# Graph network on one core: the last stage scores a whole unit first, then transposes, projects and aggregates

## The chip, the cores and the metric

The kernel runs on one core of a Trainium2 chip. A core has TensorE (matrix products, PE in the rows), VectorE (DVE), ScalarE (ACT), GpSimd (POOL) and the queue of SyncE (SP) that issues the transfers. The metric is the device time of one execution in microseconds (us).

## The reference

Input are 32 graphs of 256 nodes with 256 features each, and their adjacency matrices. A first network of three layers (attention by scores of source and target, aggregation, layer norms, a feed-forward part of width 1024) is followed by the second network, which is what the change touches:

```python
h = jnp.maximum(_layernorm(x, axis=-1), 0.0)
Wh = jnp.einsum('bnf,fo->bno', h, W)
e = (Wh @ a1)[:, :, None] + (Wh @ a2)[:, None, :]
e = jnp.where(e > 0, e, 0.2 * e)
e = jnp.where(adj > 0, e, NEG_INF)
attention = softmax(e, axis=2)
kth = top_k(attention, 16)[0][:, :, -1:]
attention = jnp.where(attention < kth, 0.0, attention)
x = x + elu(jnp.einsum('bij,bjo->bio', attention, Wh))
```

## The kernel before

All engines run programs written by hand, in the order of the code, and wait for each other by counting semaphores (`wait_ge(semaphore, count)`); `wait_alone` is such a wait with an empty instruction behind it. Nothing reorders the work. Two graphs make a unit: 512 nodes, as 4 tiles of 128 nodes by 256. There are 16 units (GROUPS). The three layers take 48 unit steps; the state of all units stays on the chip. Products in float32 are made of three matmuls each, since every operand is split into a high and a low part (`_hi`, copied by ScalarE, and `_lo`, the difference, by VectorE), in `split_product` (L823 to L825).

The last stage, the second network, has one step for each of its 16 units; `final_steps` calls each engine's `final_step(k, p)` with k from 0 to 15 and p = k % 2. The work of a unit:

- ScalarE normalises it (`final_norm`, L615), TensorE transposes it (`transpose_h`, L867) into half of z_ps, ScalarE and VectorE split it (`h_hi` L658, `h_low` L1196) into ht_hi and ht_lo.
- TensorE multiplies it with W (`project`, into y_ps; split by L746 and L1362 into parts of gt_hi and gt_lo) and computes the scores into s_ps (`final_scores`: for each graph the mask times -9e15, L980, and the target's part, then the source's part tile by tile, `source_part`). Scores are computed from h and W a, so projection is not needed for them.
- ScalarE and VectorE make the leaky logits in prob (L774, L1369). VectorE finds the 8 largest (L1376), negates the largest (`neg_max`, L1379), replaces the 8 (L1384), finds the next 8 (L1392) and keeps the weights at or above the 16th (L1401). ScalarE makes the exponentials (L639), which need `neg_max`.
- TensorE transposes the weights (`transpose_prob`, L846) into the other half of z_ps, these are split (L649, L1167), and it aggregates them with the projected features (`aggregate`) into z_ps again, over the transposed weights.
- ScalarE makes both parts of elu: relu of the negated and scaled sum (L757, `neg_inv`, which VectorE makes at L1451), relu of the scaled sum (L761), and the exponential of the first (L765). GpSimd adds the two to the state (L582, L585). Its next instruction is the mask of a later unit from the adjacency (L577, int32 to bfloat16). SyncE stores the unit and loads the adjacency of another.

TensorE's step before: projection of unit k+1; scores of k+1 but for the last two tiles' source part; weights of k transposed; h of k+2 transposed; the rest of the scores of k+1; aggregation of k. ScalarE's `elu_parts(k-1)` stands ahead of its split of the weights of k, since the transposes overwrite the sums that it reads.

## Time and profile before

| | |
|---|---|
| median of 3 runs | 1666.32 us (1665.7 to 1668.3) |
| the profiled execution | 1664.76 us, span 1663.0 us, mean granted clock 0.984 |
| TensorE busy | 1577.4 us (95%) |
| VectorE, ScalarE, GpSimd busy | 1365.2 (82%), 1229.9 (74%), 882.6 us (53%) |
| chain that ended last | PE 73%, DVE 14%, ACT 7%, issue 3%, POOL 1% |

The shares are averages over the whole span; the last stage is its last 260 us or so. A row of a timeline gives the start from the span's start, the duration, engine, line, operation and tiles; neighbours of one kind are merged (x4), and their duration is then from the first's start to the last's end. What stands in brackets is the idle time before it and what ended it. A "granted clock" of 1.00 is TensorE's 2.4 GHz, 0.50 is 1.2 GHz.

### The profile page before, as it was taken

The numbers are of one execution on the slowest core, as the hardware profiler recorded it, in microseconds if no ns is written. First come the engines' busy times: TensorE is split into PE (matmuls) and PEld (weight loads), VectorE is DVE, ScalarE is ACT, GpSimd is POOL, SyncE is SP. The second block draws the span as 40 slices with busy tenths as digits, with TensorE's granted clock in tenths as the row PEclk, the third lists the DMA queues.
The fourth block names the chain that finished last, engine by engine and source line by source line (L and its number), as shares of the span: only waits on it lengthen the run. The fifth ranks groups of instructions, "written<-read, shape, count | busy, mean of one in ns | idle before, by whom it ended". The sixth has DMA issues, their size and how long they took to land.

```text
span 1663.0 us, 35626 instructions
## 1 busy us (share of the span) xinstructions
PE 1577.4 (95%) x10736; PEld 1452.5 (87%) x10752; DVE 1365.2 (82%) x4027; ACT 1229.9 (74%) x2441; POOL 882.6 (53%) x728
## 2 busy tenths in 40 slices
PE   3699999999999999999999999999999999999994
PEld 3699999999999999999999989898989898888884
DVE  6689898989887878788888788888888875887774
ACT  2687878787877777777777777777777764787784
POOL 2355555555554545454545356666666666445544
PEclk9799999999999999999999999999999999999997
DMA  5210101010101000000000110101010101122111
GB/s 177 90 63 32 63 32 63 32 63 6 46 7 39 6 13 6 13 6 13 6 13 6 58 45 19 38 19 38 19 38 19 38 14 51 52 76 74 64 52 51
DMA packets 54505, 64.75 MB, mean 39 GB/s; under 512 B 2624, under 2 KB 47168, under 8 KB 54336
## 3 DMA queue, kind: packets, MB, share of 16 engines
q1 hardware_dynamic: 54464, 64.25, 11.8%
q8 instruction: 20, 0.33, 0.1%
q14 instruction: 21, 0.17, 0.0%
HBM read 51.66 MB, written 12.58 MB: 39 GB/s over the span
## 4 chain that ended last, share of the span: by engine, by line
PE 73%; DVE 14%; ACT 7%; issue 3%; POOL 1%; DVEq 1%; ACTq 0%; DMA 0%; POOLq 0%; SPq 0%
PE y_ps L825 11%; PE y_ps L823 11%; PE y_ps L824 11%; PE z_ps L823 7%; PE z_ps L824 7%; PE z_ps L825 7%; PE s_ps L823 4%; PE z_ps L867 3%; PE s_ps L825 3%; PE s_ps L824 3%; DVE pt_lo L1167 2%; DVE stats L1037 2%; DVE relu_stats L1066 2%; ACT w_raw L639 2%; ACT vec L757 1%
## 5 line engine op out<-in xcount | busy, mean ns | idle before, releaser
L823 PE MATMUL y_ps<-w_hi,gt_hi 128*128 128x256 f32 x1536 | 439.5, 286 | 0.0
L824 PE MATMUL y_ps<-w_lo,gt_hi 128*128 128x256 f32 x1536 | 435.6, 284 | 0.0
L825 PE MATMUL y_ps<-w_hi,gt_lo 128*128 128x256 f32 x1536 | 435.4, 283 | 0.0
L672 ACT ACTIVATE z_ps<-z_ps,b_col 128x512 f32<-128x512 f32 x384 | 254.2, 662 | 169.8 <-PE z_ps L825 155.3
L823 PE MATMUL z_ps<-ht_hi,w_hi 128*128 128x512 f32 x768 | 305.1, 397 | 11.6 <-DVE ht_lo L1196 10.6
L824 PE MATMUL z_ps<-ht_lo,w_hi 128*128 128x512 f32 x768 | 300.7, 392 | 0.0
L825 PE MATMUL z_ps<-ht_hi,w_lo 128*128 128x512 f32 x768 | 299.6, 390 | 0.0
L824 PEld LDWEIGHTS y_ps<-w_lo,gt_hi 128*128 128x128 f32 x1536 | 295.6, 192 | 1.9
L823 PEld LDWEIGHTS y_ps<-w_hi,gt_hi 128*128 128x128 f32 x1536 | 295.6, 192 | 1.9
L825 PEld LDWEIGHTS y_ps<-w_hi,gt_lo 128*128 128x128 f32 x1536 | 295.5, 192 | 0.0
L488 POOL TENSOR_TENSOR h_bias<-h,vec 128x1024 f32 (+1 forms) x48 | 115.3, 2402 | 331.6 <-DVE neg_max L1159 281.2
L1202 DVE TENSOR_TENSOR gt_lo<-z_ps,gt_hi 128x512 fp32r<-128x512 f32 x384 | 259.1, 681 | 32.8 <-ACT gt_hi L675 31.3
L675 ACT ACTIVATE gt_hi<-z_ps 128x512 fp32r<-128x512 f32 x384 | 230.6, 601 | 12.1
L506 POOL TENSOR_TENSOR state<-state,vec 128x1024 f32 (+1 forms) x48 | 115.6, 2408 | 143.3 <-DVE state L1054 143.3
L823 PEld LDWEIGHTS z_ps<-ht_hi,w_hi 128*128 128x128 f32 x768 | 145.1, 189 | 38.2 <-DVE ht_lo L1196 11.0
L825 PEld LDWEIGHTS z_ps<-ht_hi,w_lo 128*128 128x128 f32 x768 | 144.5, 188 | 31.0
L824 PEld LDWEIGHTS z_ps<-ht_lo,w_hi 128*128 128x128 f32 x768 | 145.2, 189 | 24.8
L1105 DVE SCALAR_TENSOR_TENSOR g_raw<-state,vec 128x256 bf16<-128x256 f32 (+1 forms) x384 | 158.1, 458 | 4.4 <-ACT state L615 4.4
L1213 DVE TENSOR_TENSOR state<-y_ps,h_bias 128x512 f32 (+1 forms) x96 | 66.3, 690 | 107.1 <-PE y_ps L825 107.1
L664 ACT ACTIVATE h<-h,shift,rstd 128x256 f32<-128x256 f32 x192 | 99.8, 590 | 66.0 <-POOL shift L478 66.0
L493 POOL TENSOR_TENSOR h_bias<-h_bias,vec 128x1024 f32 (+2 forms) x48 | 115.1, 2398 | 31.9 <-DVE neg_max L1159 25.3
L639 ACT ACTIVATE prob<-prob,neg_max 128x256 f32<-128x256 f32 x192 | 95.4, 499 | 35.8 <-DVE neg_max L1159 35.8
(123 smaller groups left out, 3738.1 us busy)
## 6 DMA issues: line engine op xcount, KB each, us to landing
h_bias<-in_adj SPq DMA_DIRECT2D x19, 512.0 KB, 3.6
state<-in_x SPq DMA_DIRECT2D x16, 512.0 KB, 3.6
mask<-mask_store SPq DMA_DIRECT2D x32, 256.0 KB, 2.7
w_raw<-in_x SPq DMA_DIRECT2D x16, 512.0 KB, 3.5
out_x<-state SPq DMA_DIRECT2D x16, 512.0 KB, 3.0
w_raw<-in_adj SPq DMA_DIRECT2D x13, 512.0 KB, 4.4
w_raw<-in_w SPq DMA_DIRECT2D x12, 512.0 KB, 4.5
mask_store<-mask SPq DMA_DIRECT2D x16, 256.0 KB, 4.2
```

The lines of the kernel that those rows point to most:

```text
L488: nc.gpsimd.tensor_tensor(hb, h[:, :, :], row(l, "gamma1"), ALU.mult).then_inc(gamma1_done, 1)
L493: nc.gpsimd.tensor_tensor(hb, hb, row(l, "b2"), ALU.add).then_inc(h_bias_done, 1)
L506: nc.gpsimd.tensor_tensor(unit_state(t), unit_state(t), row(l, "gamma2"), ALU.mult).then_inc(gamma2_done, 1)
L639: ins = nc.scalar.activation(to[:, c, :], prob[:, c, :], ACT.Exp, bias=neg_max[:, c:c + 1], scale=scale, accum_out=row_sum[:, c:c + 1])
L664: ins = nc.scalar.activation(h[:, c, :], h[:, c, :], ACT.Identity, scale=rstd[:, c:c + 1], bias=shift1[:, c:c + 1])
L672: nc.scalar.activation(z_ps[:, f % RING, :], z_ps[:, f % RING, :], ACT.Gelu, bias=b1_col[:, bass.ds(l * FB + f, 1)]).then_inc(g_done, 1)
L675: nc.scalar.activation(gt_hi[:, f, :], z_ps[:, f % RING, :], ACT.Copy).then_inc(g_hi_done, 1)
L823: nc.tensor.matmul(out_ap, l_hi, r_hi, start=(first and n == 0), stop=False)
L824: nc.tensor.matmul(out_ap, l_hi, r_lo, start=False, stop=False)
L825: ins = nc.tensor.matmul(out_ap, l_lo, r_hi, start=False, stop=(last and n == len(pairs) - 1))
L1105: ins = nc.vector.scalar_tensor_tensor(products[:, c, s, :], rows(c), 1.0, w, ALU.mult, ALU.mult, accum_out=src_dst[:, s, c:c + 1])
L1202: nc.vector.tensor_tensor(gt_lo[:, f, :], z_ps[:, f % RING, :], gt_hi[:, f, :].bitcast(F32), ALU.subtract).then_inc(g_split, 1)
```

## The change

Only the last stage is changed.

- The logits have two tiles, taken in turn (`fprob`): prob, and the second half of w_raw, free by then. The transposed h has two homes (`fht_hi`, `fht_lo`): ht_hi and ht_lo, and two parts of gt_hi and gt_lo. So ScalarE may make logits of unit k+1 before the weights of unit k are kept, and h of k+2 may be split while h of k+1 is still read.
- TensorE's step becomes: all scores of k+1; weights of k transposed; h of k+2 transposed; projection of k+1; aggregation of k.
- ScalarE's step becomes: logits of k+1, split of the weights of k, split of h of k+2, norm of k+3, split of the projection of k+1, exponentials of k+1, exit of k. The exit reads the sums once (`scale_result`), four copies scaled by `row_inv`; Relu of the negated copy, Relu and Exp follow, each over all 1024 numbers (`elu_exp`). `neg_inv` is gone.
- VectorE's step becomes: logits of k+1, low part of the weights of k, reciprocal of k, low part of h of k+2, selection of k+1 (`select`), low part of the projection of k+1.
- GpSimd makes the mask of k+3 instead of k+2 in step k, and that of unit 2 ahead of the steps.

The core of the diff:

```diff
+        fht_hi = [ht_hi, gt_hi[:, 4:4 + KB, :]]
+        fht_lo = [ht_lo, gt_lo[:, 4:4 + KB, :]]
         elu_neg = vec[:, 1, 0:TILES, :]
-        elu_pos = vec[:, 2, 0:TILES, :]
+        scaled = vec[:, 2, 0:TILES, :]
...
+        weight, prob_1 = (w_raw[:, i, :].rearrange("p (c n) -> p c n", n=N) for i in range(2))
+        fprob = [prob[:, :, :], prob_1]
...
             def final_step(k, p):
...
                 wait_alone(pool, kept_done, k + 1)
                 if not (isinstance(k, int) and k == 0):
                     add_result(k - 1)
-                if not (isinstance(k, int) and k + 2 >= GROUPS):
-                    final_mask(k + 2, p, (k + 2) // 2)
+                if not (isinstance(k, int) and k + 3 >= GROUPS):
+                    final_mask(k + 3, 1 - p, (k + 3) // 2)
...
             relu_root(2 * GROUPS - 1)
+            final_mask(2, 0, 1)
             final_steps(pool, final_step)
...
-            def elu_parts(d):
+            def scale_result(d):
                 act.wait_ge(agg_done, UNITS + d + 1)
-                act.wait_ge(neg_inv_done, d + 1)
+                act.wait_ge(inv_done, UNITS + d + 1)
                 if not (isinstance(d, int) and d == 0):
                     act.wait_ge(out_ready, d)
                 for c in range(TILES):
-                    ins = nc.scalar.activation(elu_neg[:, c, :], agg_ps[:, c, :], ACT.Relu,
-                                               scale=neg_inv[:, c:c + 1])
-                ins.then_inc(neg_part, 1)
-                for c in range(TILES):
-                    ins = nc.scalar.activation(elu_pos[:, c, :], agg_ps[:, c, :], ACT.Relu,
+                    ins = nc.scalar.activation(scaled[:, c, :], agg_ps[:, c, :], ACT.Identity,
                                                scale=row_inv[:, c:c + 1])
                 ins.then_inc(agg_read, 1)
+
+            def elu_exp(d):
+
+                act.wait_ge(agg_read, d + 1)
+                nc.scalar.activation(elu_neg, scaled, ACT.Relu, scale=-1.0).then_inc(neg_part, 1)
+                nc.scalar.activation(scaled, scaled, ACT.Relu)
                 act.wait_ge(neg_part, d + 1)
                 nc.scalar.activation(elu_neg, elu_neg, ACT.Exp, scale=-1.0).then_inc(elu_done, 1)
...
+            def final_edges(d, p):
+
+                act.wait_ge(scores_done, UNITS + d + 1)
+                if not isinstance(d, int) or d >= 2:
+                    act.wait_ge(kept_done, d - 1)
+                elif d == 0:
+                    act.wait_ge(pt_done, UNITS)
                 else:
-                    act.wait_ge(kept_done, d)
-                nc.scalar.activation(prob[:, :, :], s_ps[:, :, :], ACT.Relu,
+                    act.wait_ge(x1_done, GROUPS)
+                nc.scalar.activation(fprob[p], s_ps[:, :, :], ACT.Relu,
                                      scale=1.0 - SLOPE).then_inc(edges_done, 1)
...
             def final_step(k, p):
...
+                if more:
+                    final_edges(k + 1, 1 - p)
+                transposed_hi(UNITS + k, pt_ps)
                 if two_more:
-                    final_norm(k + 2)
-                exps(UNITS + k, weight, 1.0)
+                    h_hi(k + 2, UNITS, fht_hi[p])
+                if three_more:
+                    final_norm(k + 3)
                 if more:
                     project_hi(k + 1, 1 - p)
-                if not (isinstance(k, int) and k == 0):
-                    elu_parts(k - 1)
-                transposed_hi(UNITS + k, pt_ps)
-                if two_more:
-                    act.wait_ge(scores_done, UNITS + k + 2)
-                    h_hi(k + 2, UNITS)
-                if more:
-                    final_edges(k + 1)
+                    act.wait_ge(inv_done, UNITS + k + 1)
+                    exps(UNITS + k + 1, fprob[1 - p], weight, 1.0)
+                scale_result(k)
+                elu_exp(k)
...
             def final_scores(d, p):
                 pe.wait_ge(mask3_done, d + 1)
+                pe.wait_ge(ht_split, KB * (UNITS + d + 1))
                 if not (isinstance(d, int) and d == 0):
                     pe.wait_ge(leaky_done, d)
...
             def final_step(k, p):
                 more = not (isinstance(k, int) and k == GROUPS - 1)
                 if more:
-                    project(k + 1)
                     final_scores(k + 1, 1 - p)
                 if not (isinstance(k, int) and k == 0):
                     pe.wait_ge(agg_read, k)
...
                 if more:
-                    final_scores_end()
+                    project(k + 1, 1 - p)
                 aggregate(UNITS + k, agg_ps, wh_hi[p], wh_lo[p])
...
+            def select(d, p):
+                top_eight(d, p)
+                replace_top(d, p)
+                keep_top(d)
+                keep(d, p)
+
+            select(0, 0)
+            final_moments(GROUPS - 1)
...
                 if more:
-                    h_low(u + 1)
-                final_logits(k)
-                top_eight(k)
-                replace_top(k)
-                keep_top(k)
-                keep(k)
-                if isinstance(k, int) and k == 0:
-                    final_moments(GROUPS - 1)
-                if more:
-                    project_low(k + 1, 1 - p)
+                    final_logits(k + 1, 1 - p)
                 transposed_low(u, pt_ps)
                 if not (isinstance(k, int) and k == 0):
-                    dve.wait_ge(elu_done, k)
+                    dve.wait_ge(agg_read, k)
                 invert(u)
-                dve.wait_ge(inv_done, u + 1)
-                nc.vector.tensor_scalar(neg_inv[:, :], row_inv[:, :], -1.0, None, ALU.mult
-                                        ).then_inc(neg_inv_done, 1)
+                if not (isinstance(k, int) and k + 2 >= GROUPS):
+                    h_low(u + 2, fht_hi[p], fht_lo[p])
+                if more:
+                    select(k + 1, 1 - p)
+                    project_low(k + 1, 1 - p)
```

In the lists below each row is one or several instructions of an engine in program order, with line, operation and tiles. ScalarE's step of unit 12, before (w_raw holds the weights, gt_hi the projection's high part, vec the two parts of elu):

```order
L615 ACTIVATE h<-state,relu_shift,relu_rstd 128x256 x4
L639 ACTIVATE w_raw,row_sum<-prob,neg_max 128x256 x4
L746 ACTIVATE gt_hi<-y_ps 128x512 x2
L757 ACTIVATE vec<-z_ps,neg_inv 128x256 x4
L761 ACTIVATE vec<-z_ps,row_inv 128x256 x4
L765 ACTIVATE vec<-vec 128x1024
L649 ACTIVATE pt_hi<-z_ps 128x512 x2
L658 ACTIVATE ht_hi<-z_ps 128x512 x2
L774 ACTIVATE prob<-s_ps 128x1024
```

And the same step after, where lines have moved by some numbers (w_raw is here also the second logits tile):

```order
L780 ACTIVATE w_raw<-s_ps 128x1024
L651 ACTIVATE pt_hi<-z_ps 128x512 x2
L660 ACTIVATE ht_hi<-z_ps 128x512 x2
L617 ACTIVATE h<-state,relu_shift,relu_rstd 128x256 x4
L748 ACTIVATE gt_hi<-y_ps 128x512 x2
L641 ACTIVATE w_raw,row_sum<-w_raw,neg_max 128x256 x4
L759 ACTIVATE vec<-z_ps,row_inv 128x256 x4
L766 ACTIVATE vec<-vec 128x1024
L767 ACTIVATE vec<-vec 128x1024
L769 ACTIVATE vec<-vec 128x1024
```

The logits (L774, now L780) have moved from the step's end to its beginning, the exponentials from ahead of the split of the weights (L649, now L651) to behind it, and the exit, now three passes over 1024 numbers behind four scaled copies, from the middle to the end.

TensorE around the transposes of the weights, before (s_ps are scores, z_ps the transposes):

```order
L825 MATMUL s_ps<-dst_hi,ht_lo 128x256
L846 MATMUL z_ps<-ident,w_raw 128x128 x8
L867 MATMUL z_ps<-ident,h 128x128 x8
L823 MATMUL s_ps<-dst_hi,ht_hi 128x256
L824 MATMUL s_ps<-dst_lo,ht_hi 128x256
L825 MATMUL s_ps<-dst_hi,ht_lo 128x256
```

And after (y_ps is the projection, gt_hi the second home of h):

```order
L831 MATMUL s_ps<-dst_hi,gt_lo 128x256
L852 MATMUL z_ps<-ident,w_raw 128x128 x8
L873 MATMUL z_ps<-ident,h 128x128 x8
L829 MATMUL y_ps<-x_hi,gt_hi 128x256
L830 MATMUL y_ps<-x_lo,gt_hi 128x256
L831 MATMUL y_ps<-x_hi,gt_lo 128x256
```

Behind the two groups of transposes stood the rest of the scores; now the whole projection stands there, and all scores ahead of them.

## Rows read from the trace of the kernel before

**Rows 1.** Windows, one step: us, busy PE, PEld, DVE, ACT, POOL, clock, DMA share, GB/s.
```profile
1504.13:1518.99 14.86, 13.75 (x104) 12.72 (x104) 11.87 (x31) 11.94 (x29) 7.51 (x4) 1.00 0.21 69
```

**Rows 2.** Waits inside that step: waiter <- waited for: us in total, times, longest.
```profile
PE z_ps L846 <- ACT vec L761: 1.1, 1, 1.1
```

**Rows 3.** Tile neg_max over twelve steps: count, ns least/median/most, first and last start.
```profile
L1379 DVE TENSOR_SCALAR neg_max<-top_lists x12: 499/510/550, 1445.6 to 1609.0; 128x4 f32<-128x4 f32 x12
```

**Rows 4.** Timeline, one step of ScalarE: start us, us, line, op, tiles [idle before].
```profile
1501.16 1.04 ACT L774 ACTIVATE prob<-s_ps 128x1024 f32<-128x1024 f32 x1
...
1505.61 0.51 ACT L639 ACTIVATE w_raw<-prob,neg_max 128x256 f32<-128x256 f32 x1 [1.47 <-DVE neg_max L1379]
...
1507.59 1.06 ACT L746 ACTIVATE gt_hi<-y_ps 128x512 fp32r<-128x512 f32 x2
...
1509.98 1.58 ACT L761 ACTIVATE vec<-z_ps,row_inv 128x256 f32<-128x256 f32 x4
...
1511.41 1.10 ACT L765 ACTIVATE vec<-vec 128x1024 f32<-128x1024 f32 x1
```

**Rows 5.** Timeline of VectorE, the same step.
```profile
1500.82 1.29 DVE L1196 TENSOR_TENSOR ht_lo<-z_ps,ht_hi 128x512 fp32r<-128x512 f32 x2 [0.54 <-ACT ht_hi L658]
...
1502.22 1.23 DVE L1369 SCALAR_TENSOR_TENSOR prob<-s_ps,prob 128x1024 f32<-128x1024 f32 x1
...
1503.55 1.41 DVE L1376 MAX8 top_lists<-prob 128x8 f32<-128x256 f32 x4
...
1505.06 0.51 DVE L1379 TENSOR_SCALAR neg_max<-top_lists 128x4 f32<-128x4 f32 x1
...
1513.44 1.29 DVE L1167 TENSOR_TENSOR pt_lo<-z_ps,pt_hi 128x512 fp32r<-128x512 f32 x2 [1.96 <-ACT pt_hi L649]
...
1514.84 0.29 DVE L1451 TENSOR_SCALAR neg_inv<-row_inv 128x4 f32<-128x4 f32 x1
```

**Rows 6.** Timeline of GpSimd, the same step and its neighbour.
```profile
1502.78 2.77 POOL L577 TENSOR_SCALAR mask<-h_bias 128x1024 bf16<-128x1024 int32 x1
...
1512.75 2.36 POOL L582 TENSOR_TENSOR state<-state,vec 128x1024 f32 x1 [7.20 <-ACT vec L765]
...
1515.25 2.41 POOL L585 TENSOR_TENSOR state<-state,vec 128x1024 f32 x1
...
1517.63 2.77 POOL L577 TENSOR_SCALAR mask<-h_bias 128x1024 bf16<-128x1024 int32 x1
```

**Rows 7.** Timeline of TensorE where the last stage begins.
```profile
1401.36 0.58 PE L823 MATMUL s_ps<-ht_hi,dst_hi 128*128 128x512 f32 x1
...
1407.23 0.28 PE L823 MATMUL y_ps<-x_hi,ht_hi 128*128 128x256 f32 x1
...
1410.10 1.04 PE L867 MATMUL z_ps<-ident,h 128*128 128x128 f32 x8
...
1418.45 0.58 PE L823 MATMUL s_ps<-ht_hi,dst_hi 128*128 128x512 f32 x1 [0.62 <-POOL mask L577]
```

**Rows 8.** Timeline of GpSimd there: the masks of units 1 and 2.
```profile
1415.56 2.79 POOL L577 TENSOR_SCALAR mask<-h_bias 128x1024 bf16<-128x1024 int32 x1
...
1425.83 2.78 POOL L577 TENSOR_SCALAR mask<-h_bias 128x1024 bf16<-128x1024 int32 x1
```

**Rows 9.** Timeline of VectorE there.
```profile
1416.10 0.53 DVE L1379 TENSOR_SCALAR neg_max<-top_lists 128x4 f32<-128x4 f32 x1
...
1426.16 0.73 DVE L1451 TENSOR_SCALAR neg_inv<-row_inv 128x4 f32<-128x4 f32 x1
...
1431.16 0.17 DVE L1379 TENSOR_SCALAR neg_max<-top_lists 128x4 f32<-128x4 f32 x1
```

**Rows 10.** Windows: TensorE's granted clock at the beginning of the last stage.
```profile
1414.00:1417.00 3.00, 3.00 (x16) 3.00 (x15) 2.79 (x9) 2.79 (x5) 3.00 (x2) 0.50 0.00 0
```

**Rows 11.** Timeline at the end: VectorE's last neg_max, GpSimd's last instruction.
```profile
1636.64 0.17 DVE L1379 TENSOR_SCALAR neg_max<-top_lists 128x4 f32<-128x4 f32 x1
...
1657.15 2.34 POOL L585 TENSOR_TENSOR state<-state,vec 128x1024 f32<-128x1024 f32 x1
```

More of the change, by code:

```diff
@@ L961, in project, with source_part @@
                         ins.then_inc(wh_done, 1)
-            def source_part(c, last):
+            def source_part(c, p, last):
+                t_hi, t_lo = fht_hi[p], fht_lo[p]
                 own = slice(c * P, (c + 1) * P)
                 return split_product(s_ps[:, c, :],
-                                     [(ht_hi[:, k, own], ht_lo[:, k, own],
+                                     [(t_hi[:, k, own], t_lo[:, k, own],
                                        wa_hi[:, k:k + 1].to_broadcast([P, N]),
@@ L982, in final_scores @@
                                      start=True, stop=False)
-                    hts = [part[:, :, b * N:(b + 1) * N] for part in (ht_hi, ht_lo)]
+                    hts = [part[:, :, b * N:(b + 1) * N] for part in (fht_hi[p], fht_lo[p])]
                     split_product(s_ps[:, tiles, :],
@@ L989, in final_scores @@
                                   first=False, last=False)
-                for c in range(NB):
-                    source_part(c, c == NB - 1)
-            def final_scores_end():
-                for c in range(NB, TILES):
-                    ins = source_part(c, c == TILES - 1)
+                for c in range(TILES):
+                    ins = source_part(c, p, c % NB == NB - 1)
                 ins.then_inc(scores_done, 1)
```

63 lines of the change are left out of this document (28 added, 35 removed).

## The prediction

> **What bounds the kernel now.** I read four things in this order: the windows of one step of the last stage, the waits inside it, the timelines of the engines over it, and the timelines of the stage's beginning and end. The stage has 16 steps, one per unit, and between the second and the fourteenth `neg_max` they repeat exactly: 12 starts from 1445.6 to 1609.0 us, so (1609.0 - 1445.6) / 11 = 14.85 us a step [rows 3]. In one step TensorE is busy 13.75 of 14.86 us, ScalarE 11.94, VectorE 11.87, GpSimd 7.51 [rows 1]. TensorE is nearly the bound: its one real gap is the 1.1 us before the transposes of the weights, which wait for ScalarE's second exit pass (L761) [rows 2]. So no order of the same work can take more than 14.86 - 13.75 = 1.11 us off a step. The reader should also see what GpSimd does: two additions, then a mask, back to back from 1512.75 to 1520.40 [rows 6].
>
> **The step of the new order, ring by ring.** A step can't be shorter than the longest loop of waits from one step to the next.
>
> *TensorE alone.* Its matmuls are the same in number and shape, so 13.75 us. I cost the edits that only rename homes (two logits tiles, two homes of h) at nothing in themselves.
>
> *ScalarE and VectorE.* Logits of unit k+1 start at L774. From there: 1.06 to VectorE's L1369 (1501.16 to 1502.22), 1.33 to what follows it, 1.40 for pt_lo with the reciprocal (1513.44 to 1514.84), 1.40 for ht_lo (1500.82 to 1502.22), 1.51 for the first maxima (1503.55 to 1505.06) [rows 4, 5]. So `neg_max` comes up 6.70 us after L774. Then 0.17 for it when nothing holds it [rows 9] and 0.04 to the exponentials, 1.98 for these (1505.61 to 1507.59), 1.58 for four scaled copies out of PSUM, as L761 [rows 4]. The change then waits for its own copies; no row shows ScalarE waiting for itself just so, so I bound this by 0 and 0.15 and take 0.05. The three passes over 1024 numbers (Relu, Relu, Exp) are priced by L765, 1.10 us; since L765 starts 0.15 before the four of L761 have ended (1511.41 against 1511.56), each costs 0.95 to 1.10 on the engine, and I take 0.98. Before, this exit was two times four copies and one pass, 1.43 + 1.43 + 1.10; now it is longer by some 0.6 us, but only its first 1.58 stand before the transposes. Sum to the next L774: 6.70 + 0.17 + 0.04 + 1.98 + 1.58 + 0.05 + 2.94 = 13.46 us. That is under TensorE's 13.75.
>
> *GpSimd.* This is the ring I worry about. From the end of the exit's Exp: 0.24 to the first addition (1512.51 to 1512.75), 2.50 and 2.38 for the two, so the mask starts 5.12 after it [rows 6]. `neg_max` comes up 6.58 after it (6.70 less the 0.12 by which L774 starts ahead of the Exp's end), that is 1.46 us into the mask. And the mask holds `neg_max` up: it takes 0.17 us alone, but 0.51 at 1505.06, and ends at 1505.57, 0.02 after the mask that ran from 1502.78 to 1505.55 [rows 5, 6]; all 12 of rows 3 are that long. But at the stage's beginning two of VectorE's small instructions of this kind came 0.54 and 0.33 us into a mask, at 1416.10 and 1426.16, and ended at 1416.63 and 1426.89, each 1.07 us after the mask's start and 1.72 before its end [rows 8, 9]. So the mask lets go of them once at 1.05, and holds again at 2.28, where the regular ones arrive. At 1.46 no row shows either. The two ends: it is free there, and the ring is the 13.46 above; or it is held to the mask's end, and the ring is 5.12 + 2.79 + 0.04 + 1.98 + 1.63 + 0.98 + 0.98 + 1.10 = 14.62 us. Between them, as the mask may let go every third of its 2.77: 1.05 is followed by 1.91, and the ring is 14.62 - 0.86 = 13.76. Two of these three give TensorE's 13.75 or its like. I take 13.76, a gain of 1.09 a step.
>
> The Trainium skill ("SBUF — State Buffer", section "Who interferes with whom") says that a VectorE instruction in a two-port mode and a GpSimd instruction exclude each other and that the later one "fully blocks" until the first is through. The 12 regular rows agree (0.51 us and an end 0.02 after the mask's); the two at the beginning do not, by 1.72 us each. By the page alone the step would be the 14.62 of the second rival.
>
> **The beginning.** Before, TensorE projected unit 1 (from 1413.2) while it could not yet score it, because the mask of unit 1 is ready only at 1418.35 (1415.56 + 2.79) [rows 7, 8]. Now scores come first, so projection has lost this cover: TensorE sits from 1411.1 to 1418.45, then scores (5.87, as 1401.36 to 1407.23), transposes twice (1.0 each), projects (2.87, as 1407.23 to 1410.10) and aggregates (as many matmuls of the size, 2.9) [rows 7]. So the scores of unit 1 end at 1424.3 and `neg_max` of unit 1 starts at 1424.4 + 6.70 = 1431.1, against 1431.16 [rows 9]; that of unit 2 at 1424.3 + 7.8 + 5.87 + 0.1 + 6.70 = 1444.8, against 1445.6. But a TensorE that has idled is slow: after the 2 us pause before, it had 0.50 of its clock (1.2 instead of 2.4 GHz) over the whole of 1414 to 1417 [rows 10]. After 7.3 us of pause it resumes at that level; if that lasts 3.4 us it costs some 1.6, with 0 and 3.4 as bounds. Unit 2 then stands at 1446.4, 0.8 us behind.
>
> **The end.** After the last unit's `neg_max` (1636.64, [rows 11]) the order is the same, with the exit longer by 0.7 on the path (4.7 instead of 3.96). `neg_inv` is gone from VectorE, 0.29 a step, off the path.
>
> **Sum.** From unit 2: 12 steps of 13.76 and a last one of 12.4 (no ht_lo, 1.40 less) put the last `neg_max` at 1446.4 + 165.1 + 12.4 = 1623.9, 12.7 us earlier than 1636.64; less 0.7 at the end, 12.0. For waits that no longer find any slack at 13.76 (0.1 a step, an estimate between 0 and 0.15) I take 1 off: 11 us. The profiled execution before took 1664.76 (span 1663.0), so 1653.8; the median of the runs is 1666.32, 1.56 above, and by that 1655.3.
>
> **Rivals.**
> - *As forecast: `neg_max` is let go inside the mask.* 1655.3, with 1650.5 (no half clock, step of 13.6) and 1659 as its own bounds. For it: the two rows at 1.07. Against: both arrived in the mask's first third.
> - *The mask holds `neg_max` to its end.* Step 14.62: 0.23 x 11 = 2.5 gained, 0.8 lost at the beginning, 0.7 in the exit, about 1 gained in the last step, where no mask runs: 2 us, 1664.3 (1661 to 1667). For it: 12 rows of 12 in the regular steps. TensorE then still waits about 0.9 us a step.
> - *The exit is too long for the ring: slower.* The same hold, but ScalarE's three passes don't overlap (1.10 each) and its wait for itself costs 0.15: the ring is 14.62 + 0.12 x 2 + 0.10 = 14.96, and with the half clock's upper bound (1.8 more at the beginning) the sum is 0.11 x 12 + 2.6 + 0.7 - 1 = 3.6 slower, 1670. It decides from a ring of 14.85 on; each 0.1 above costs 1.2 us. For it: the exit's added 0.6 us is on GpSimd's ring from end to end. Against: L765's early start.
> - *A table load.* Identity stands beside Exp and Relu in every step now; a load before an Exp would cost more than a us twice a step. The program has no load inside the loop, before or after, so I give it next to nothing.
>
> **How the numbers follow.** Forecast 0.52, held mask 0.34, too long an exit 0.14. A change of under 0.2% (3.3 us) can't be told from none. Faster: nearly all of the first and a fifth of the second, 0.57. Within: four fifths less a bit of the second and some of both others, 0.30. Slower: 0.13. The range runs from the first's lower bound 1650.5 to 1668.5, which takes in the held mask and part of the third.
>
> **What would show it.** `neg_max` every 13.7 to 13.9 us, its row at 0.2 to 0.7 us, no wait of TensorE before the weights' transposes and 1.0 of clock from about 1422 on: forecast. `neg_max` of 1.2 us or more, ending 0.02 after each mask, and steps of 14.6: held mask. The exponentials' wait for `neg_max` (1.47 now, [rows 4]) is where it would stand. First scores of unit 1 at 1418.4 with a gap of 7 us ahead of them: the beginning. I would be wrong altogether if projection or aggregation waited for VectorE's low parts, which by the sums above are ready 1 us or more ahead.

## The result, and the profile after

The changed kernel takes 1647.82 us (median of 4 runs, 1647.68 to 1651.05) against 1666.32: ratio 0.9892, 95% interval 0.9877 to 0.9907. It is 18.5 us faster, where 11 were forecast, and lies 2.7 us below the range's lower end. The profiled executions differ by 17.1 us (spans 1663.0 and 1645.9).

The page of the changed kernel, span, busy times and chain:

```profile
span 1645.9 us, 35610 instructions
...
PE 1572.7 (96%) x10752; PEld 1450.7 (88%) x10752; DVE 1351.3 (82%) x4011; ACT 1239.9 (75%) x2409; POOL 882.7 (54%) x728
...
PE 82%; DVE 12%; issue 3%; ACT 1%; POOL 1%; DVEq 1%; DMA 0%; POOLq 0%; SPq 0%; ACTq 0%
```

PE's share of the chain rose from 73% to 82%. The windows' row of one step (columns as in [rows 1]), the `neg_max` rows (as [rows 3]), and the waits over three steps (waiter, waited for: us in total, times, longest):

```profile
1500.00:1513.62 13.62, 13.62 (x105) 12.80 (x105) 11.15 (x31) 12.53 (x29) 7.71 (x4) 1.00 0.27 81
```

```profile
L1381 DVE TENSOR_SCALAR neg_max<-top_lists x13: 170/171/173, 1445.2 to 1606.1; 128x4 f32<-128x4 f32 x13
```

```profile
POOL state L583 <- ACT vec L769: 17.1, 3, 5.8
DVE w_raw L1371 <- ACT w_raw L780: 4.5, 2, 2.2
DVE prob L1371 <- ACT prob L780: 2.1, 1, 2.1
ACT w_raw L641 <- DVE neg_max L1381: 1.5, 3, 0.5
ACT w_raw L780 <- PE s_ps L831: 1.1, 2, 0.5
PEld s_ps L989 <- issue: 0.8, 3, 0.3
ACT prob L780 <- PE s_ps L831: 0.4, 1, 0.4
```

The reader is to see three things. TensorE is busy all of the window, and no line of the waits has PE for waiter (PEld is its weight load): the 1.1 us of [rows 2] are gone and nothing took their place. `neg_max` starts 13 times from 1445.2 to 1606.1, so a step is 160.9 / 12 = 13.41 us, against 14.85. And its row is 0.17 us each time, where [rows 3] had 0.51: the mask no longer holds it. The mask and `neg_max` of one step, GpSimd's timeline and VectorE's:

```profile
1497.42 2.77 POOL L578 TENSOR_SCALAR mask<-h_bias 128x1024 bf16<-128x1024 int32 x1
```

```profile
1498.82 0.17 DVE L1381 TENSOR_SCALAR neg_max<-top_lists 128x4 f32<-128x4 f32 x1
```

It comes 1.40 us into a mask of 2.77 us, and 1.40 to 1.58 in the twelve of these steps that have a mask. The forecast took it to be let go there, and it is.

**Why the step lost 1.45 us and not 1.11.** TensorE's timeline, first of the kernel before, then of the changed one, around the transposes of the weights (L846, now L852):

```profile
1510.23 0.28 PE L825 MATMUL s_ps<-dst_hi,ht_lo 128*128 128x256 f32 x1
1511.62 1.09 PE L846 MATMUL z_ps<-ident,w_raw 128*128 128x128 f32 x8 [1.11 <-ACT vec L761]
1512.55 1.04 PE L867 MATMUL z_ps<-ident,h 128*128 128x128 f32 x8
```

```profile
1505.64 0.27 PE L830 MATMUL s_ps<-dst_lo,gt_hi 128*128 128x256 f32 x1
1505.75 0.28 PE L831 MATMUL s_ps<-dst_hi,gt_lo 128*128 128x256 f32 x1
1505.86 1.04 PE L852 MATMUL z_ps<-ident,w_raw 128*128 128x128 f32 x8
1506.74 1.04 PE L873 MATMUL z_ps<-ident,h 128*128 128x128 f32 x8
```

A matmul of 128x256 has a row of 0.28 us, but the next one starts 0.11 us after it. Read by starts, the pause before was 1511.62 - 1510.23 = 1.39 us where an unbroken row needs 0.11: it cost 1.28 us, of which the bracket shows 1.11 and the drawn-out end of the matmul ahead of it hides 0.17. Behind the pause the transposes took 0.93 (1511.62 to 1512.55), now 0.88. By starts, averaged over six steps, the aggregation's 24 matmuls took 2.98 us before and take 2.88. These are 1.28 + 0.05 + 0.10 = 1.43 of the 1.45. So the pause is the larger part, and 0.15 us is work that ran slower in the old order; no run shows why.

**The beginning.** Windows of the changed kernel where the stage begins, and the first matmul of the scores of unit 1:

```profile
1414.00:1417.00 3.00, 0.00 (x0) 0.00 (x0) 2.90 (x11) 2.12 (x4) 3.00 (x2) 0.66 0.00 0
1417.00:1420.00 3.00, 2.43 (x6) 1.98 (x7) 2.51 (x8) 1.25 (x6) 0.51 (x1) 0.50 0.35 112
1420.00:1424.00 4.00, 4.00 (x21) 3.04 (x21) 1.73 (x9) 0.00 (x0) 1.44 (x3) 0.78 0.14 49
```

```profile
1417.57 0.61 PE L989 MATMUL s_ps<-mask,neg_diag 128*128 128x512 bf16 x1 [7.23 <-POOL mask L578]
```

TensorE waits 7.23 us for the mask of unit 1 and then has 0.50 of its clock for 3 us (1.2 GHz), and 0.78 in the mean over the next 4. The `neg_max` of unit 1 comes at 1431.78 (1431.16 in [rows 9]), that of unit 2 at 1445.18 (1445.6).

**The end.** The last `neg_max` is at 1618.29, 18.35 us earlier than in [rows 11]; the last addition of GpSimd ends at 1642.45, 17.04 earlier. So the end gives 1.3 us back. GpSimd's last row, and TensorE's window over the last aggregation of the changed kernel and of the kernel before:

```profile
1640.11 2.34 POOL L586 TENSOR_TENSOR state<-state,vec 128x1024 f32<-128x1024 f32 x1
```

```profile
1627.00:1633.00 6.00, 5.49 (x24) 5.20 (x24) 0.43 (x2) 0.07 (x1) 2.92 (x2) 0.50 0.26 87
```

```profile
1645.50:1650.60 5.10, 4.60 (x24) 4.40 (x24) 2.25 (x3) 0.06 (x1) 2.26 (x1) 0.63 0.31 103
```

The same 24 matmuls take 5.49 us at 0.50 of the clock, and took 4.60 at 0.63 in the mean: 0.9 us. From their end to the end of the last addition it is 1642.45 - 1632.89 = 9.56 us, where it was 1659.49 - 1650.51 = 8.98: the exit is longer by 0.6. The way up to them is 0.2 shorter.

### The profile page after: what moved, and what is told of

The parts are those of the page before. It is cut to its first block, busy times and chain, and to the rows that moved or that the text cites. A ratio compares the mean times of both kernels' runs of the same rounds, so it can differ in the third digit from the quotient of the medians.

```text
span 1645.9 us, 35610 instructions
## 1 busy us (share of the span) xinstructions
PE 1572.7 (96%) x10752; PEld 1450.7 (88%) x10752; DVE 1351.3 (82%) x4011; ACT 1239.9 (75%) x2409; POOL 882.7 (54%) x728
## 4 chain that ended last, share of the span: by engine, by line
PE 82%; DVE 12%; issue 3%; ACT 1%; POOL 1%; DVEq 1%; DMA 0%; POOLq 0%; SPq 0%; ACTq 0%
PE y_ps L831 12%; PE y_ps L829 12%; PE y_ps L830 12%; PE z_ps L829 8%; PE z_ps L830 8%; PE z_ps L831 8%; PE s_ps L829 5%; PE s_ps L831 4%; PE s_ps L830 4%; PE z_ps L873 3%; DVE pt_lo L1169 2%; DVE stats L1039 2%; DVE relu_stats L1068 2%; DVE state L1215 1%; PE s_ps L841 1%
```

## The experiments

Twelve kernels were run. In each section the step is the distance of `neg_max` rows in the middle of the stage, and the ratio is that to the kernel before in the same comparison. The kernel before had medians from 1665.45 to 1667.43 us in these comparisons, so a difference of a us or two between medians of two sections is not one that they can show; steps and spans are set beside it.

### Less work for TensorE

The changed kernel, with one matmul in place of the three of each product of the projection, so the low parts are left out of it.

```diff
-                    ins = split_product(y_ps[:, c, :],
-                                        [(t_hi[:, k, at], t_lo[:, k, at],
-                                          wo_hi[:, k, :], wo_lo[:, k, :]) for k in range(KB)])
+                    for k in range(KB):
+                        ins = nc.tensor.matmul(y_ps[:, c, :], t_hi[:, k, at], wo_hi[:, k, :],
+                                               start=(k == 0), stop=(k == KB - 1))
```

> Leaves out part of the computation: the projection is made of one matmul instead of three (8 for 24 a step). Theory A: the step of 13.41 us is TensorE's own pace, with no gap in it; 16 matmuls of 0.12 us less give 1.9 us room, and the step falls until the next ring is met, to 12.9 or less (in the changed kernel ScalarE waits 0.5 us for the scores and 0.5 us for neg_max): 14 steps x 0.5 = 7 us or more under the changed kernel, about 1640. Theory B: the ring of ScalarE and VectorE, worked out as 13.46, sets the step; then it stays at 13.4 and the time within 1 us of 1647.8 but for the beginning.

Measured: 1639.31 us, ratio 0.9841 (0.9824 to 0.9857), step 12.80. The waits over three steps:

```profile
PE z_ps L829 <- DVE pt_lo L1169: 3.2, 3, 1.1
```

With 16 matmuls less, some 1.9 us at 0.12 each, the step falls by 0.6 and TensorE waits 1.1 for VectorE by its bracket (1.28 with the 0.17 that a bracket leaves out). So TensorE's own pace sets the 13.41, and the loop of ScalarE and VectorE stands close behind at 12.80. In this kernel ScalarE goes without a pause from the exit's Exp to the next logits.

### The one-pass exit alone

The kernel before, with the new exit and without `neg_inv`; the order is the old one.

```diff
+                    ins = nc.scalar.activation(elu_pos[:, c, :], agg_ps[:, c, :], ACT.Identity,
                                                scale=row_inv[:, c:c + 1])
                 ins.then_inc(agg_read, 1)
+                act.wait_ge(agg_read, d + 1)
+                nc.scalar.activation(elu_neg, elu_pos, ACT.Relu, scale=-1.0).then_inc(neg_part, 1)
+                nc.scalar.activation(elu_pos, elu_pos, ACT.Relu)
...
-                nc.vector.tensor_scalar(neg_inv[:, :], row_inv[:, :], -1.0, None, ALU.mult
-                                        ).then_inc(neg_inv_done, 1)
```

> The kernel before with the one-pass exit alone (four scaled copies, then Relu, Relu, Exp on 1024 numbers), order and tiles as before. Theory A: TensorE's wait of 1.1 us was for the second pass over PSUM, so the transposes come 1.4 us sooner; but the three passes now stand ahead of the split of the transposed weights, which leaves ScalarE where it was to within 0.1 us, and what is gained is only the wait of 1.15 us that ScalarE had before the split of h: up to 1.0 a step, 1651 to 1655. Rival: aggregation then waits for the split weights and all of it is given back: 1664 to 1668.

Measured: 1662.07 us, ratio 0.9974 (0.9964 to 0.9984), step 14.57. That lies between the two that were expected, nearer to the rival. VectorE's `neg_max` rows, and the waits over three steps:

```profile
L1378 DVE TENSOR_SCALAR neg_max<-top_lists x12: 171/583/866, 1447.7 to 1608.2; 128x4 f32<-128x4 f32 x12
```

```profile
DVE pt_lo L1166 <- ACT pt_hi L649: 8.6, 4, 2.2
ACT w_raw L639 <- DVE neg_max L1378: 4.6, 3, 1.7
...
PE z_ps L822 <- DVE pt_lo L1166: 2.5, 2, 1.2
```

The wait for L761 is gone from TensorE, and a wait for pt_lo of up to 1.2 us came in its place, while `neg_max` takes up to 0.87 us. The exit alone is worth 0.3 us a step.

### The old exit in the new order

The changed kernel with two times four copies and VectorE's `neg_inv` behind the reciprocal.

```diff
-                    ins = nc.scalar.activation(scaled[:, c, :], agg_ps[:, c, :], ACT.Identity,
-                                               scale=row_inv[:, c:c + 1])
+                    ins = nc.scalar.activation(elu_neg[:, c, :], agg_ps[:, c, :], ACT.Relu,
+                                               scale=neg_inv[:, c:c + 1])
+                ins.then_inc(neg_part, 1)
+                for c in range(TILES):
+                    ins = nc.scalar.activation(scaled[:, c, :], agg_ps[:, c, :], ACT.Relu,
+                                               scale=row_inv[:, c:c + 1])
...
+                nc.vector.tensor_scalar(neg_inv[:, :], row_inv[:, :], -1.0, None, ALU.mult
+                                        ).then_inc(neg_inv_done, 1)
```

> The changed kernel with the two-pass exit of before. Theory A: the exit no longer stands before anything that TensorE waits for: the sums are read 3.2 us ahead of the next transposes, the second pass takes 1.43 of that, and the exit is 0.5 shorter in all. Step 13.41 as before, time 1647 to 1648. Rival: the one-pass exit is what freed TensorE; the step goes back by 0.5 us or more, 1655 or more.

Measured: 1659.55 us, ratio 0.9957 (0.9941 to 0.9974), step 14.02: 11.7 us slower than the changed kernel by the medians, 0.61 us in each step; the theory that it costs nothing fell. VectorE's timeline, and GpSimd's beside it:

```profile
1499.62 0.17 DVE L1179 RECIPROCAL row_inv<-row_sum 128x4 f32<-128x4 f32 x1
1499.82 1.75 DVE L1458 TENSOR_SCALAR neg_inv<-row_inv 128x4 f32<-128x4 f32 x1
1501.49 1.28 DVE L1201 TENSOR_TENSOR gt_lo<-z_ps,gt_hi 128x512 fp32r<-128x512 f32 x2
```

```profile
1499.13 2.42 POOL L588 TENSOR_TENSOR state<-state,vec 128x1024 f32 x1
```

`neg_inv` comes 0.69 us into the second addition and ends at 1501.57, 0.02 after it (1499.13 + 2.42 = 1501.55). The low part of h and the selection stand behind it on VectorE. The reciprocal, 0.2 us ahead in the same addition, is not held. That is its kind and not its place: in the last stage of all the traces together 210 reciprocals of this size began 0.38 to 2.13 us into an addition, and none took more than 0.17 us. This made two theories: the exit costs only by the hold on `neg_inv`, or it costs by itself, since the transposes wait until both passes have read z_ps.

### `neg_inv` in another form

The same kernel, with a `scalar_tensor_tensor` for `neg_inv`.

```diff
-                nc.vector.tensor_scalar(neg_inv[:, :], row_inv[:, :], -1.0, None, ALU.mult
-                                        ).then_inc(neg_inv_done, 1)
+                nc.vector.scalar_tensor_tensor(neg_inv[:, :], row_inv[:, :], -2.0, row_inv[:, :],
+                                               ALU.mult, ALU.add).then_inc(neg_inv_done, 1)
```

> The changed kernel with the old exit of two times four copies, as in the run before it with this exit (1659.55 us, step 14.02), but neg_inv is made by a scalar_tensor_tensor, -2 x row_inv + row_inv, instead of a tensor_scalar. Theory H: the two-pass exit was slow because GpSimd's addition held the tensor_scalar of neg_inv (1.75 us instead of 0.17) and with it the low part of h and the selection behind it. If this form isn't held, it takes 0.15 to 0.25 us, neg_max comes 1.5 us earlier, the step is 13.4 and the median 1647 to 1650. Rival X: the two-pass exit costs by itself, by the time until the sums in z_ps are read (2.9 us instead of 1.5 ahead of the transposes): then the step stays at 13.9 to 14.1 and the median at 1657 to 1660, though neg_inv is short. Rival Y: the addition holds this form too: the row is 1.7 us again and the time 1659.5.

Measured: 1658.71 us, ratio 0.9958 (0.9941 to 0.9975), step 14.02.

```profile
L1458 DVE SCALAR_TENSOR_TENSOR neg_inv<-row_inv x12: 1203/1732/1735, 1457.8 to 1611.4; 128x4 f32<-128x4 f32 x12
```

Rival Y came true: the addition holds this form as well, 1.73 us. The trace agrees here with the Trainium skill ("SBUF — State Buffer", section "Who interferes with whom"), by which a VectorE instruction with two inputs in SBUF contends with one of GpSimd that reads SBUF. The run did not tell H from X.

### `neg_inv` on ScalarE

The same exit; VectorE makes nothing between the reciprocal and the low part of h.

```diff
+                act.wait_ge(inv_done, UNITS + k + 1)
+                nc.scalar.activation(neg_inv[:, :], row_inv[:, :], ACT.Copy, scale=-1.0
+                                     ).then_inc(neg_inv_done, 1)
...
-                nc.vector.tensor_scalar(neg_inv[:, :], row_inv[:, :], -1.0, None, ALU.mult
-                                        ).then_inc(neg_inv_done, 1)
```

> The changed kernel with the old exit of two times four copies, where neg_inv is made by ScalarE (a Copy of 128x4 with scale -1, ahead of the exponentials, in the 2.3 us in which ScalarE waits there for neg_max) instead of by VectorE. VectorE's low part of h and its selection then have nothing ahead of them that GpSimd's addition holds. Theory H (the two-pass exit was slow only by that hold: 1659.55 and 1658.71 us with it, step 14.02): neg_max comes 1.6 to 1.75 us earlier in the loop, TensorE waits for nothing again, the step is 13.4 to 13.5 and the median 1647 to 1650. Rival X (the exit costs by itself: z_ps is free for the transposes only after 3.0 us of copies instead of 1.5): TensorE's wait for L765 stays at 0.4 to 0.6 us a step, the step at 13.9 to 14.0 and the median at 1656 to 1659. Between them, 13.6 to 13.8, neither alone would be the cause.

Measured: 1649.24 us, ratio 0.9901 (0.9884 to 0.9917), step 13.41. ScalarE's `neg_inv` rows, and the `neg_max` rows:

```profile
L805 ACT ACTIVATE neg_inv<-row_inv x12: 197/228/243, 1458.2 to 1604.9; 128x4 f32<-128x4 f32 x12
```

```profile
L1387 DVE TENSOR_SCALAR neg_max<-top_lists x13: 170/552/999, 1445.1 to 1606.0; 128x4 f32<-128x4 f32 x13
```

Theory H holds: without the held instruction the two-pass exit runs as fast as the one-pass exit. In the new order the new exit is worth the instruction that it takes from VectorE, and its passes nothing that can be told from zero. `neg_max` is now held in about half of the steps (median 0.55), and the step is still 13.41, as TensorE sets it.

### One tile of logits, one home of h

Two kernels, each the changed one with one of the pairs undone.

```diff
-        fprob = [prob[:, :, :], prob_1]
+        fprob = [prob[:, :, :], prob[:, :, :]]
...
-                if not isinstance(d, int) or d >= 2:
-                    act.wait_ge(kept_done, d - 1)
+                if not isinstance(d, int) or d >= 1:
+                    act.wait_ge(kept_done, d)
```

> The changed kernel with one logits tile; the logits of unit k+1 wait until the weights of unit k are kept. Theory A: they are kept at 1436.7 and the next logits start at 1439.0, so the second tile buys nothing: 1647 to 1648.5. Rival: the second tile is needed, step longer by 0.3 us or more, over 1652.

Measured: 1649.45 us, ratio 0.9898 (0.9881 to 0.9914), step 13.41, span 1645.9 us, as the changed kernel; its four runs (1647.69 to 1650.66) cover the same range as that kernel's. In the changed kernel's profile the weights of unit 1 are kept at 1436.66 and the next logits start at 1439.03: the new order leaves the old tile free in time, and the second tile buys nothing.

```diff
-        fht_hi = [ht_hi, gt_hi[:, 4:4 + KB, :]]
-        fht_lo = [ht_lo, gt_lo[:, 4:4 + KB, :]]
+        fht_hi = [ht_hi, ht_hi]
+        fht_lo = [ht_lo, ht_lo]
...
+                    act.wait_ge(wh_done, 2 * (k + 2))
                     h_hi(k + 2, UNITS, fht_hi[p])
```

> The changed kernel with one home of h; the split of h of unit k+2 waits for the projection of k+1. Theory A: projection ends 1.9 us after the transposes of h are ready, and selection stands behind the low part of h on VectorE, so neg_max and all behind it come some 1.3 to 2 us later: step 14 to 15, time 1656 to 1670. Rival: there is slack for it as for the logits, 1648.

Measured: 1659.01 us, ratio 0.9956 (0.9939 to 0.9972), step 14.07. The wait that it adds, over three steps:

```profile
ACT ht_hi L660 <- PE y_ps L832: 4.3, 3, 1.7
```

ScalarE's split of h waits for the projection that reads the one home, up to 1.7 us, and the norm, the exponentials and the exit are queued behind it. But GpSimd's mask is at work here too. In every second step `neg_max` comes 1.79 us into it and takes 1.01 us (the row of one), and the exponentials wait 0.43 us for it:

```profile
1493.18 1.01 DVE L1382 TENSOR_SCALAR neg_max<-top_lists 128x4 f32<-128x4 f32 x1
```

Without the second home the step is 0.66 us longer, some 11 us in all; how much of this is the wait for the projection and how much the hold that it moves `neg_max` into, no run tells apart. The change's parts don't add up: it needs the second home and it needs VectorE rid of `neg_inv`, and either one missing costs 0.61 to 0.66 us a step.

### How long a mask holds

The changed kernel, with twelve small instructions of the kind of `neg_max` right behind it, into a tile that nothing reads.

```diff
+                for i in range(12):
+                    nc.vector.tensor_scalar(probe[:, i, :], top8[:, :, 0], -1.0, None, ALU.mult)
```

> The changed kernel with 12 more instructions like neg_max behind it on VectorE, each 4 numbers wide and 0.08 to 0.17 us, so that they cover the mask of GpSimd from 1.6 us after its start. Theory A: the mask does not hold them until about 2 us or later and then holds the next to its end: all short but one, whose end is 0.02 after the mask's. Rival: none is held, and what was held in the kernel before was something else; or the first is held.

Measured: 1649.08 us (one run), step 13.41 in the mean of uneven ones (13.2 and 13.6). GpSimd's mask of one step, the first eleven probes in it, and the group of the last of these three, whose longest is the twelfth (count, ns least/median/most, first and last start):

```profile
1471.93 2.79 POOL L579 TENSOR_SCALAR mask<-h_bias 128x1024 bf16<-128x1024 int32 x1
```

```profile
L1385 DVE TENSOR_SCALAR probe<-top_lists x11: 156/158/159, 1472.9 to 1473.6; 128x4 f32<-128x4 f32 x11
```

```profile
L1385 DVE TENSOR_SCALAR probe<-top_lists x3: 157/158/1034, 1473.6 to 1473.7; 128x4 f32<-128x4 f32 x3
```

The eleven come 0.99 to 1.71 us into the mask and are free; the twelfth comes at 1.78 and takes 1.03, to 2.81. Over all steps the 51 probes that came 0.98 to 1.72 us into a mask took 0.16 us each, and the 79 that came from 1.73 to 2.39 ended at 2.79 to 2.88. In the rows of all runs, `neg_max`, `neg_inv` or a probe that came at 0.05 to 0.88 ended at 1.06 to 1.08, as the two of [rows 9] do. So the mask of 2.77 us holds such an instruction in its first 0.9 us and again from 1.73 on, and lets it through between. Very near its end the hold no longer counts: the `neg_max` of the kernel with the old exit came at 2.67 in each step, took 0.17 us and ended at 2.84. The `neg_max` of the changed kernel (1.40 to 1.58) uses the gap; it would be held from 0.15 us later on.

### The kernel before, with `neg_max` in another form

```diff
-                nc.vector.tensor_scalar(neg_max[:, :], top8[:, :, 0], -1.0, None, ALU.mult
-                                        ).then_inc(max_done, 1)
+                nc.vector.scalar_tensor_tensor(neg_max[:, :], top8[:, :, 0], -2.0, top8[:, :, 0],
+                                               ALU.mult, ALU.add).then_inc(max_done, 1)
```

and `neg_inv` likewise.

> The kernel before, with neg_max and neg_inv made by a scalar_tensor_tensor (-2 x a + a) instead of a tensor_scalar. It asks how much of the 18.5 us is only the escape from GpSimd's holds. Theory H: in the kernel before the mask held neg_max by 0.34 us in each step; freed, the exponentials and all behind them come 0.34 earlier, the wait of TensorE for the exit shrinks from 1.1 to 0.75, and the step is 14.5: 13 x 0.34 = 4.5 us, 1662. Rival Z: something else (the chain over ht_lo and the scores' last part) holds the step at 14.85, and the time stays at 1666. If the form is held as the other, nothing changes and neg_max stays at 0.5.

Measured: 1663.16 us, ratio 0.9983 (0.9973 to 0.9992), step 14.50.

```profile
L1379 DVE SCALAR_TENSOR_TENSOR neg_max<-top_lists x12: 164/168/170, 1445.8 to 1605.2; 128x4 f32<-128x4 f32 x12
```

It comes 2.29 us into the mask (1503.83 against 1501.54), where the old form is held, and takes 0.17. The step gains the 0.34 of the hold, and the profiled execution is 3.8 us shorter (the medians differ by 2.3, where 4.5 were expected); the rest of the 1.45 needs the order. By the section of the Trainium skill named above the form with two inputs should have been held here too, since the mask reads SBUF; the measurement decides. The mask's first piece does hold this form: in the same run `neg_inv` and `neg_max` of the stage's first unit came 0.35 and 0.55 us into a mask and took 0.70 and 0.50 us, both to 1.05. That would fit a mask that has read its input by 2.29 us; it was not tested.

### The beginning: projection first, and an earlier mask

The changed kernel with the projection of unit 1 ahead of its scores in step 0, as it stood before; and the same with the mask of unit 1 made ahead of GpSimd's scale and shift of the last state.

```diff
+                first = isinstance(k, int) and k == 0
+                if first:
+                    project(1, 1)
                 if more:
                     final_scores(k + 1, 1 - p)
...
-                if more:
+                if more and not first:
                     project(k + 1, 1 - p)
```

> The changed kernel with the projection of unit 1 ahead of its scores in step 0 alone. TensorE sat 7.2 us before the scores of unit 1, waiting for their mask. Theory A: the projection (2.9) goes into that gap, and TensorE is less long at half clock: 2.9 to 4.5 us off, 1643.3 to 1645. Rival: step 0 is bound by VectorE and ScalarE, neg_max of unit 1 stays at 1431.8, and under 1 us is gained.

Measured: 1645.60 us, ratio 0.9878 (0.9862 to 0.9895). The window where the scores begin:

```profile
1417.00:1420.00 3.00, 2.47 (x9) 1.70 (x9) 2.52 (x8) 1.21 (x6) 0.48 (x1) 0.75 0.39 117
```

```diff
-            feed_scale(last, UNITS - 1, relu_norm=2 * GROUPS - 2)
-            add_input(GROUPS - 1)
+            root(norm2_index(UNITS - 1))
+            relu_root(2 * GROUPS - 2)
             final_mask(1, 1, 0)
+            nc.gpsimd.tensor_tensor(unit_state(UNITS - 1), unit_state(UNITS - 1), row(last, "gamma2"), ALU.mult)
+            nc.gpsimd.tensor_tensor(unit_state(UNITS - 1), unit_state(UNITS - 1), row(last, "beta2"), ALU.add)
+            add_input(GROUPS - 1)
```

The first cut is the projection's, the second is what the other kernel has besides. The two instructions written out are those that `feed_scale` made; their waits and counts, not shown, are kept.

> As e7_start, and GpSimd makes the mask of unit 1 ahead of the scale and shift of the last state, when its adjacency is there (ready near 1410 instead of 1417.5). Theory A: the scores of unit 1 start at about 1412 to 1415, the transposes of the weights of unit 0 then wait for them to be kept (1420), and step 0 ends 2 to 3 us earlier than in e7_start: 1640.5 to 1642.5. Rival: unit 15's state comes 2.8 us later and its moments, which VectorE makes ahead of the logits of unit 1, hold those up: no gain over e7_start.

Measured: 1644.67 us, ratio 0.9874 (0.9857 to 0.9890). GpSimd's mask of unit 1, and the window:

```profile
1407.47 2.78 POOL L578 TENSOR_SCALAR mask<-h_bias 128x1024 bf16<-128x1024 int32 x1
```

```profile
1417.00:1420.00 3.00, 3.00 (x21) 2.71 (x21) 2.52 (x8) 1.60 (x8) 0.67 (x1) 1.00 0.00 0
```

The first cuts TensorE's idle time, and the last `neg_max` comes 1.2 us earlier (1617.07). With the second the mask is ready at 1410.25 instead of 1417.5, TensorE works at full clock in this window, and the last `neg_max` comes 3.4 us earlier than in the changed kernel (1614.86). So the lost cover of the beginning was real, and cheap to give back.

The spans fell by more, 2.2 and 4.6 us (1643.7 and 1641.3), and the rest of 1.0 and 1.2 stands at the end of the stage: the last aggregation took 5.06 and 4.50 us in these two executions and 5.49 in the changed kernel's, with less of the half clock over it (0.57 and 0.66 granted in the mean). By the medians the two kernels stand 2.2 and 3.2 us under the changed one, where 2.9 to 4.5 and 5.3 to 7.3 were expected. So both theories asked too much, and that the earlier mask gains on the first cut rests on the profiled executions alone, as the medians can't tell the two from each other.

### The last additions on VectorE

That kernel, with the two additions of the last unit made by VectorE.

```diff
-            add_result(GROUPS - 1)
...
+            dve.wait_ge(pos_part, 1)
+            nc.vector.tensor_tensor(out, out, scaled, ALU.add).then_inc(last_added, 1)
+            dve.wait_ge(elu_done, GROUPS)
+            wait_alone(dve, last_added, 1)
+            nc.vector.tensor_tensor(out, out, elu_neg, ALU.add).then_inc(out_ready, 1)
```

> The kernel with the projection first in step 0 and the mask of unit 1 ahead of the last state's scale and shift (1644.67 us), and the two additions of the last unit made by VectorE, the one of the positive part while ScalarE makes the exponential. GpSimd takes 2.34 + 0.15 + 2.34 us for them at the very end. Theory: VectorE needs 1.1 to 1.3 us for each over 1024 numbers and hides the first, so the end comes 4.83 - 1.3 = 3.5 us earlier: 1641.2. Rival: the transfer that stores the unit, or another that ends last, sets the end: then less than 1 us is gained, 1644.

Measured: 1641.59 us, ratio 0.9851 (0.9835 to 0.9868), the fastest kernel of the study that computes everything. VectorE's last two rows:

```profile
1634.32 1.23 DVE L1476 TENSOR_TENSOR state<-state,vec 128x1024 f32<-128x1024 f32 x1 [8.01 <-ACT vec L775]
1635.64 1.23 DVE L1479 TENSOR_TENSOR state<-state,vec 128x1024 f32<-128x1024 f32 x1
```

An addition takes 1.23 us here and 2.34 on GpSimd, and the first lies beside the exponential: 3.1 us between the medians, where 3.5 were expected.

## Why the prediction was wrong

**The step that failed is TensorE's floor.** The prediction took the 13.75 us of busy time of [rows 1] for the least that a step can take, and said that no order of the same work could take more than 1.11 us off. The step lost 1.45. The 0.34 us between are of two kinds. Half of it, 0.17 us, is the drawn-out end of the last matmul ahead of the pause, which busy time counts as work. The other half is work that took longer in the old order: 0.10 in the aggregation, 0.05 in the transposes. By starts the rows of the kernel before would have given 14.86 - 1.28 = 13.58; only the new order shows that the same matmuls need 13.41. Over 12 steps and a last one this is 4.4 us, the largest part of the miss. It also set the range too high: its lower end rested on a step of 13.6, which was still above the true floor.

Forecast and measured, in the profiled executions:

| term | forecast | measured |
|---|---|---|
| `neg_max` of unit 2 | 1446.4 | 1445.18 |
| from there to the last `neg_max` | 177.5 (12 x 13.76 + 12.4) | 173.11 |
| waits without slack | 1 | 0 |
| the end, longer by | 0.7 | 1.3 |
| shorter than before | 11 | 17.1 |

The differences, 1.2 + 4.4 + 1.0 - 0.6, are 6.0 of the 6.1 us of the spans. The last 1.4 is the offset between the medians and the profiled executions: 1.56 in the kernel before, 0.14 in this one.

- **The mask lets go of `neg_max` inside it:** right, and the step of 13.76 that was taken from it was not. That value let go by thirds, at 1.91; in truth an arrival at 1.46 is free at once, which was the lower of the two ends (a ring of 13.46). The rival of the held mask, 1664.3, had 0.34; the changed kernel is 0.15 us away from a hold.
- **Where `neg_max` arrives:** 1.46 was forecast and 1.40 to 1.58 measured, and this agreement is luck. The way from the logits is 0.54 us shorter than taken, and ScalarE starts them later, as it waits 0.54 us for TensorE's scores, which the forecast did not have. In the run with less matmuls that wait is gone, and `neg_max` arrives 0.88 to 1.00 us into the mask, at the very edge of its first piece. The two rows of the changed kernel:

```profile
1506.14 1.03 ACT L780 ACTIVATE w_raw<-s_ps 128x1024 f32<-128x1024 f32 x1 [0.54 <-PE s_ps L831]
1512.30 0.17 DVE L1381 TENSOR_SCALAR neg_max<-top_lists 128x4 f32<-128x4 f32 x1
```

- **The ring of ScalarE and VectorE:** 13.46 forecast, and 12.80 where it binds (the run with less matmuls). The way from the logits to `neg_max` was taken as 6.70 and is 6.16 in these two rows, since VectorE's next instruction starts up to 0.1 us before the row ahead ends and the forecast counted gaps of the old order. With a floor of 13.41 for TensorE, a ring of 13.46 would have been a tie; it was none.
- **The exit's price:** three passes start 0.95 to 0.96 us apart, as the row of L765 had suggested (0.98 taken). ScalarE's wait for its own copies is 0.03 to 0.04, where 0.05 was taken. The rows:

```profile
1501.08 1.53 ACT L759 ACTIVATE vec<-z_ps,row_inv 128x256 f32<-128x256 f32 x4
1502.65 1.06 ACT L766 ACTIVATE vec<-vec 128x1024 f32<-128x1024 f32 x1
1503.61 1.04 ACT L767 ACTIVATE vec<-vec 128x1024 f32<-128x1024 f32 x1
1504.56 1.04 ACT L769 ACTIVATE vec<-vec 128x1024 f32<-128x1024 f32 x1
```

- **"`neg_inv` is gone from VectorE, off the path":** true of the order before, and by this the term was put at nothing. In the new order it would have been the dearest instruction of VectorE: 1.75 us a step and 11.7 us in all.
- **The beginning:** the lost cover and the half clock came as forecast. By starts the scores of unit 1 took 7.9 us instead of 5.9 (2.0 more, forecast 1.6), but began at 1417.57, 0.9 earlier than taken, as the whole stage begins 0.8 earlier in this execution. The rest of the 1.2 by which unit 2 stood better is again work that was priced too high: 7.8 was taken for the transposes, the projection and the aggregation, and they took 7.5 by starts (the two transposes were put at 1.0 each, the length of their rows, where they took 0.87 and 0.79); and `neg_max` came 6.35 us after the scores of unit 2, where 6.8 was taken.
- **The end:** 1.3 for 0.7. The exit's part was right, 0.6 for 0.7; the half clock over the last aggregation (0.9 us) was not in the sum.
- **The slower rivals:** the exit too long for the ring and the table load did not come; the exit's passes overlap by 0.1, and no load stands in the loop.

What stays open: why the aggregation was 0.1 us and the transposes 0.05 us slower in the old order, why a mask holds in two pieces, and what share the mask has in the loss of the kernel with one home of h.

## What to carry to other kernels

Take an engine's floor from the distance of starts in an unbroken stretch, not from busy time beside a pause: the pause is longer than its bracket says, here by 0.17 of 1.28 us, and a range built on busy time ends too high. Leave room below it as well, since work beside a pause may itself run faster once the pause is gone (0.15 us a step here). When an order is changed, place each small instruction of VectorE against GpSimd's long ones again: 0.17 us of work became 1.75 us inside an addition, and inside a mask it was 0.17 us at 1.58 and 1.07 us at 1.73. An arrival that agrees with a forecast can do so by two errors that cancel; look at what stands ahead of it. Undo each part of a change by itself: of two second buffers, one was worth 11 us and one nothing.

## What was not expected of the hardware

- A GpSimd `tensor_scalar` from int32 to bfloat16 (2.77 us for 128x1024) holds VectorE's small `tensor_scalar` (128x4) in its first 0.9 us, to 1.06 to 1.08, and again from 1.73 us on, to 2.79 to 2.88, and lets it through between.
- GpSimd's additions of two tensors (2.34 to 2.42 us) hold it to their end; the earliest that met one came 0.36 us into it and took 2.00 us (`neg_max` of the first unit in the run with less matmuls), those of the run with two passes mostly 0.69 us and 1.75. A reciprocal of the same size was never held in the last stage of any run: 210 rows inside additions and 14 inside masks, all of 0.17 us.
- A `scalar_tensor_tensor` of two SBUF inputs was held by such an addition (1.73 us) and by the mask's first piece (0.50 and 0.70 us), and not by the mask's second piece (0.17 us).
- After 7.2 us without work TensorE had 0.50 of its clock for 3 us and 0.78 over the next 4; with two pauses of 2.0 and 2.15 us instead (the run with projection first) it had 1.00 ahead of the scores and 0.75 over the same 3 us.
